# Third stage of a four-layer graph kernel: the softmax scale moves from the turned exponentials to the finished product

### What does this kernel compute?

```
Wh = einsum('bnf,of->bno', h, W)
att = (Wh @ a1)[:, :, None] + (Wh @ a2)[:, None, :]
att = _bn(att, g1, b1)
att = where(att >= 0, att, 0.2 * att)
att = _bn(att, g2, b2)
att = softmax(att, axis=2)
att = att * adj
h_prime = einsum('bij,bjo->bio', att, Wh)
h_prime = _bn(h_prime, g3, b3)
return elu(h_prime)
```

### What does the change do?

The turn back becomes a plain transpose by the identity, with no diagonal matrix, so it waits for the exponentials alone. VectorE takes the four reciprocals in one instruction, after all four chunks. A new step on TensorE, ahead of the product, multiplies each column of reciprocals, broadcast to a 128 x 128 weight, by the identity: every partition of bank 6 then holds the reciprocals of all 512 rows. ScalarE copies them to SBUF where it copied the product before. VectorE multiplies bank 7 by them as the product leaves PSUM, ahead of the four masks of the next batch; the statistics follow the masks.

```diff
-        diag = tzT
+        shares = tzT
@@ ScalarE
-            def product_out(t):
-                act.wait_ge(s_hp, t + 1)
-                if not (isinstance(t, int) and t == 0):
-                    act.wait_ge(s_hpst, 16 * t)
-                    act.wait_ge(s_hps, t)
-                act.copy(hpT[:], bank[7][:]).then_inc(s_hpe, 1)
-
-            def third(t, p, first, last):
+            def keep_shares(t, first):
+                act.wait_ge(s_rb, t + 1)
+                if not first:
+                    act.wait_ge(s_hpe, t)
+                act.copy(shares[:], bank[6][:]).then_inc(s_rc, 1)
+
+            def third(t, p, first, second, last):
                 for c in range(C):
                     act.wait_ge(s_mx, C * t + c + 1)
...
                 if not first:
-                    product_out(t - 1)
+                    keep_shares(t - 1, second)
                 if not last:
                     normed_all(t + 2, p)
@@ VectorE
-            def row_diag(t, c):
-
-                dve.wait_ge(s_ex, C * t + c + 1)
-                dve.reciprocal(rrec[:, c:c + 1], rsum[:, c:c + 1]).then_inc(s_rr, 1)
-                dve.wait_ge(s_rr, C * t + c + 1)
-                dve.tensor_scalar(diag[:, c * P:(c + 1) * P], ident[:], rrec[:, c:c + 1], None,
-                                  ALU.mult).then_inc(s_dg, 1)
+            def row_shares(t, first):
+
+                dve.wait_ge(s_ex, C * (t + 1))
+                if not first:
+                    dve.wait_ge(s_rb, t)
+                dve.reciprocal(rrec[:], rsum[:]).then_inc(s_rr, 1)
+
+            def product_out(t, first):
+
+                dve.wait_ge(s_hp, t + 1)
+                if not first:
+                    dve.wait_ge(s_hpst, 16 * t)
+                    dve.wait_ge(s_hps, t)
+                dve.wait_ge(s_rc, t + 1)
+                dve.tensor_tensor(hpT[:], bank[7][:], shares[:], ALU.mult).then_inc(s_hpe, 1)
...
-            def third(t, first, last):
+            def third(t, first, second, last):
 
                 for c in range(C):
                     row_max(t, c, first)
-                for c in range(C):
-                    row_diag(t, c)
                 if not last:
                     for c in range(2):
                         third_leaky(t + 1, c)
-                masked(t, 0)
-                masked(t, 1)
+                row_shares(t, first)
+                if not first:
+                    product_out(t - 1, second)
+                for c in range(C):
+                    masked(t, c)
                 if not first:
                     third_stats(t - 1)
-                masked(t, 2)
-                masked(t, 3)
@@ TensorE
-            def third_turn_back(t):
-                for c in range(C):
+            def third_turn_back(t, first):
+                for c in range(C):
+                    if c == 2 and not first:
+                        pe.wait_ge(s_rc, t)
                     if c == 3:
                         pe.wait_ge(s_pa, C * t + 1)
                     for k in range(C):
                         if c == 0:
-                            pe.wait_ge(s_dg, C * t + k + 1)
-                        ins = mm(bank[PB[c]][:, k * P:(k + 1) * P], PTs[k][:, c * P:(c + 1) * P],
-                                 diag[:, k * P:(k + 1) * P], True, True)
+                            pe.wait_ge(s_ex, C * t + k + 1)
+                        ins = pe.transpose(bank[PB[c]][:, k * P:(k + 1) * P], PTs[k][:, c * P:(c + 1) * P], ident[:])
                     ins.then_inc(s_pt, 1)
+
+            def shares_out(t):
+
+                pe.wait_ge(s_rr, t + 1)
+                pe.wait_ge(s_pa, C * t + 3)
+                for c in range(C):
+                    ins = mm(bank[6][:, c * P:(c + 1) * P], rrec[:, c:c + 1].broadcast_to((P, P)), ident[:], True, True)
+                ins.then_inc(s_rb, 1)
...
             with pe.Fori(1, B - 1) as t:
-                third_turn_back(t)
+                third_turn_back(t, False)
                 third_turn(t + 1, False)
+                shares_out(t)
                 third_product(t, False)
-            third_turn_back(B - 1)
+            third_turn_back(B - 1, False)
+            shares_out(B - 1)
             third_product(B - 1, False)
```

More of the change, by code:

```diff
@@ L391, in build @@
         s_rr = sem("s_rr")
-        s_dg = sem("s_dg")
+        s_rb = sem("s_rb")
+        s_rc = sem("s_rc")
         s_pt = sem("s_pt")
@@ L901, in _ @@
             normed_all(1, 1)
-            third(0, 0, True, False)
-            third(1, 1, False, False)
+            third(0, 0, True, False, False)
+            third(1, 1, False, True, False)
             with act.Fori(0, (B - 4) // 2) as i:
[L905 to L909, removed]
+                third(i * 2 + 2, 0, False, False, False)
+                third(i * 2 + 3, 1, False, False, False)
+            third(B - 2, 0, False, False, True)
+            third(B - 1, 1, False, False, True)
+            keep_shares(B - 1, False)
             act.wait_ge(s_st3, STAT3)
@@ L1326, in _ @@
                 third_leaky(0, c)
[L1327 to L1330, removed]
+            third(0, True, False, False)
+            third(1, False, True, False)
+            with dve.Fori(2, B - 1) as t:
+                third(t, False, False, False)
+            third(B - 1, False, False, True)
+            product_out(B - 1, False)
             third_stats(B - 1)
@@ L1658, in _ @@
             third_turn(0, True)
-            third_turn_back(0)
+            third_turn_back(0, True)
             third_turn(1, False)
+            shares_out(0)
             third_product(0, True)
             with pe.Fori(1, B - 1) as t:
-                third_turn_back(t)
+                third_turn_back(t, False)
                 third_turn(t + 1, False)
+                shares_out(t)
                 third_product(t, False)
-            third_turn_back(B - 1)
+            third_turn_back(B - 1, False)
+            shares_out(B - 1)
             third_product(B - 1, False)
```

### Where does the old version spend its time?

How to read it: one execution, slowest core, us unless ns; L and a number is a source line. 1 busy time by engine, 2 the same in 40 slices (tenths; PEclk the granted TensorE clock), 3 DMA queues, 4 the chain that set the end, 5 groups by cost and what they waited for, 6 DMA issues and landing times.

```text
span 888.3 us, 14912 instructions
## 1 busy us (share of the span) xinstructions
PE 809.6 (91%) x4371; PEld 610.8 (69%) x4371; DVE 695.9 (78%) x1852; ACT 441.6 (50%) x854; POOL 363.2 (41%) x419
## 2 busy tenths in 40 slices
PE   3699999999999999999999989474899999879995
PEld 1477687678678677778778768464677778556663
DVE  3748678779779779779779776799699999758986
ACT  0233333333343442443342442399788888368884
POOL 0124323323324324324423421101666666258996
PEclk9699999999999999999999999655699999969998
DMA  7020320320220220220221100260032324134422
GB/s 239 24 69 3 96 89 7 94 93 2 94 94 12 83 94 13 82 94 28 66 94 48 47 24 24 75 224 7 29 95 75 102 71 142 59 98 129 143 90 66
DMA packets 49166, 67.03 MB, mean 75 GB/s; under 512 B 3632, under 2 KB 21872, under 8 KB 49008
## 3 DMA queue, kind: packets, MB, share of 16 engines
q1 hardware_dynamic: 49136, 66.69, 23.2%
HBM read 49.86 MB, written 16.81 MB: 75 GB/s over the span
## 4 chain that ended last, share of the span: by engine, by line
PE 37%; issue 24%; DVE 18%; POOL 11%; ACT 8%; DMA 1%; POOLq 0%; DVEq 0%; SPq 0%; ACTq 0%
PE bank L1435 19%; PE wide L1435 6%; PE bank L1634 3%; ACT zT L861 2%; POOL c_lo L654 2%; POOL msg L660 2%; ACT AT L861 2%; PE bank L1439 2%; PE bank L1441 2%; PE bank L1440 2%; POOL xk L638 2%; PE bank L1445 2%; DVE AT L1110 1%; DVE Sx L1089 1%; DVE x2k L101 1%
## 5 line engine op out<-in xcount | busy, mean ns | idle before, releaser
L1439 PE MATMUL bank<-c_hi,conv_hi 128*128 128x256 f32 x416 | 122.1, 294 | 1.4 <-POOL c_lo L654 1.3
L1441 PE MATMUL bank<-c_hi,conv_lo 128*128 128x256 f32 x416 | 117.9, 283 | 0.0
L1440 PE MATMUL bank<-c_lo,conv_hi 128*128 128x256 f32 x416 | 117.5, 282 | 0.0
L1439 PEld LDWEIGHTS bank<-c_hi,conv_hi 128*128 128x128 f32 x416 | 79.3, 191 | 11.3 <-issue 7.1
L1440 PEld LDWEIGHTS bank<-c_lo,conv_hi 128*128 128x128 f32 x416 | 79.1, 190 | 0.7
L1441 PEld LDWEIGHTS bank<-c_hi,conv_lo 128*128 128x128 f32 x416 | 79.0, 190 | 0.0
L706 POOL TENSOR_SCALAR zT<-AT,c,d 128x512 f32<-128x512 f32 x64 | 56.6, 888 | 46.1 <-DVE AT L1279 23.4
L799 ACT ACTIVATE AT<-bank 128x512 f32<-128x512 f32 x48 | 27.1, 607 | 94.4 <-PE bank L1435 94.4
L1435 PE MATMUL bank<-adj,xk 128*128 (+1 forms) x128 | 59.6, 610 | 10.1 <-DMA adj<-adj_t 10.1
L87 POOL TENSOR_TENSOR na_y<-na_v,power 128x4 f32<-128x4 f32 x16 | 16.5, 1030 | 114.3 <-DVE na_v L81 114.3
L697 POOL TENSOR_TENSOR AT<-AT,hidT 128x512 f32<-128x512 f32 x32 | 40.7, 1272 | 48.1 <-ACT hidT L853 48.1
(11 more groups left out here) (298 smaller groups left out, 2303.9 us busy)
## 6 DMA issues: line engine op xcount, KB each, us to landing
adj<-adj_t SPq DMA_DIRECT2D x21, 1024.0 KB, 7.2
xk<-x_tok SPq DMA_DIRECT2D x16, 256.0 KB, 2.8
xT<-x_fm SPq DMA_DIRECT2D x16, 256.0 KB, 2.9
x_dram<-c1w SPq DMA_DIRECT2D x16, 256.0 KB, 2.0
wh_dram<-whk SPq DMA_DIRECT2D x16, 256.0 KB, 2.1
ebc<-ei_dram SPq DMA_DIRECT2D x16, 256.0 KB, 3.5
whk<-wh_dram SPq DMA_DIRECT2D x16, 256.0 KB, 2.7
hp_dram<-nT SPq DMA_DIRECT2D x16, 256.0 KB, 2.0
```

Of the source, the lines that this page charges most:

```text
L1439: pe.matmul(out_, w[0], x[0], start=start, stop=False)
L1440: pe.matmul(out_, w[0], x[1], start=False, stop=False)
L1441: return pe.matmul(out_, w[1], x[0], start=False, stop=stop)
```

### How long did it take before?

| | before |
|---|---|
| time, median of 3 runs | 889.79 us (889.73 to 890.17) |
| profiled execution, own time | 890.22 us |
| its span | 888.3 us |
| PE busy over the span | 809.6 us (91%) |
| DVE busy over the span | 695.9 us (78%) |
| ACT busy over the span | 441.6 us (50%) |
| POOL busy over the span | 363.2 us (41%) |

### Faster or slower?

New time over old: 0.9912, so faster.

| | before | after |
|---|---|---|
| time, median | 889.81 us | 882.02 us |
| lowest to highest of 4 runs | 889.73 to 890.17 | 881.35 to 882.40 |
| profiled execution, own time | 890.22 us | 881.35 us |
| its span | 888.3 us | 879.5 us |

The ratio is 0.9912, with a 95% interval of 0.9897 to 0.9928: 7.8 us faster. The profiled execution after is the fastest of its four, so the two spans lie 8.8 us apart.

The account below looks back on a forecast made before the run. A loop over TensorE and VectorE was to set the third-stage turn at 8.29 us, against 8.98. 0.69 us less over 14 turns (9.7), first batch 1.5 more, last batch paying 0.9: about 10.3 less, 879.5 us, between 876 and 885.

Parts of the forecast that it names:

- The price of a transpose: Third stage, turn back: as a plain transpose 16 records in 1.75 us instead of 32 in 3.57, saving 1.82 us.
- The spreading: Third stage, TensorE: spreading the reciprocals adds four fp32 products of 128 columns, eight records or 0.89 us a turn.
- The loop over two engines: Third-stage turn, TensorE and VectorE: scores turn, spreading, product, product out, first mask, last quarter back, about 0.25 hand-offs: 8.29 us.
- TensorE's own work: Third stage, per turn: TensorE's work without waits for other engines falls to about 8.05 us.
- the 14 turns: Third stage: each turn 0.69 us shorter, over 14 turns 9.7 us less.
- Two terms that cancelled: Two links of the third-stage turn: product 3.66 us (4.55 less 0.89), last quarter of the turn back 0.44 us.
- The way to the other side: Third stage: product leaves PSUM later, delaying next Wh load and masks; waits of 0.8 us, turns 9.1, 892 us; slower 0.08.
- the last batch: End of the third stage: the last batch pays the spreading in the open, 0.9 us more.
- the opening batch: Start of the third stage: the first batch gains some 1.5 us more, beyond the turns.

### Why was the prediction right?

The prediction was 879.5 us in a range of 876 to 885; the kernel took 882.02 us, 7.8 us less than before where 10.3 were forecast. What would set the time was named rightly. Two terms of the turn were each off by 0.2 us and cancelled, and one term came out near its forecast by luck.

**Main cause.** The turn back as a transpose takes half the records of the fp32 product with the diagonals (16 instead of 32, each 0.11 us apart), and TensorE was what set the turn before. With the turn back made an fp32 product by the identity again, and all else as changed, a turn went from 8.32 to 9.65 us and the kernel took 900.8 us, 1.35% more than before the change. Without the transpose the change would have been a loss. The shorter wait for VectorE's diagonals is not the main cause, but it has a part: the product and the first quarter of the turn back took 4.55 us in a row before and 4.33 in that run, so the wait was 0.22. In all the turn of 8.98 us loses 1.82 by the transpose and 0.22 by that wait, and gains 0.89 by the spreading of the reciprocals and 0.49 in which TensorE now waits for VectorE: 8.32.

**The price of a transpose.** The prediction took it from the turn of the scores, 1.75 us for 16 records, against 3.57 for the product with the diagonals. Where the chain holds the first three quarters of the turn back, in the kernel with the first mask moved ahead of the product out and the load of `Wh` issued early, they take 0.44 and 0.87 us, or 1.75 for all four without a wait; with the identity product the four took 3.57 (0.89, 1.79, 0.89). The step held. The Trainium skill, page "TensorE: Matmul & The Clock Gate", section "Terms", calls the transpose mode four times faster for fp32. These runs show a ratio of 2.04 for whole 128 x 128 blocks, 3.57 to 1.75; here the measurement decides.

**The spreading stands in the path.** The prediction charged its full 0.89 us to the turn, and the chain shows 0.89. With the spreading left out (and with it the division by the row sums), and the load of `Wh` issued early, the turn was 7.71 us instead of 8.32 and the kernel took 868.4 us. So the scale's new way gives back about a third of what the transpose gains, 0.61 of 1.82; it is not the full 0.89, as VectorE's product out then waits for ScalarE's copy. It also buys something: with the transpose alone put into the kernel before, VectorE still building the diagonals and the division by the row sums left out, the turn was 8.56 us on VectorE's queue and the kernel took 883.9 us. There only 0.42 of the transpose's 1.82 us show. Moving the scale takes four reciprocals and four diagonals from VectorE for one reciprocal and one multiply, and in spite of the spreading the turn is 0.24 us shorter for it.

**The loop over two engines.** The prediction named what would set the turn: turn of the scores, spreading, product, product out, first mask, last quarter of the turn back, in all 8.29 us. The chain after is that loop, link by link: 1.75, 0.89, 3.45, 0.23 to the product out, 0.60, 0.74 for the mask, 0.66 for the last quarter with its start, in all 8.32. That it is a loop and not TensorE's own work was shown by putting the first mask ahead of the product out and issuing the load of `Wh` early: 8.07 us a turn and 876.5 us. Of the 5.9 us between that trace's span and the changed kernel's, 3.0 stand in the 14 turns and 2.4 ahead of the third stage, where the two kernels are the same.

**Two terms that cancelled.** The prediction put the product at 3.66 us, which is 4.55 less a quarter of the turn back. The 4.55 held the 0.22 us of waiting for the diagonals, which the change removes, and the product took 3.45. It put the last quarter of the turn back at 0.44, and that took 0.66, as its first record is 0.22 slower behind the wait for the mask. So the sum is right to 0.03 us in part by luck, and TensorE's own work after the change is 7.83 us (1.75, 0.89, 3.44 and 1.75), not the 8.05 of the prediction.

**The way to the other side.** The prediction's strongest danger was that the product leaves PSUM later and the load of the next `Wh` with it, for turns of 9.1 us and 892 us in all. In the changed kernel no wait for that load stands in the turns. But with the product out put one mask later, and the load left behind it, the load came on the chain, TensorE waited 10.6 us for it over the third stage, a turn took 8.98 us on average, and the kernel 892.3 us, slower than before the change. So the danger is real. That the time is the 892 us named is chance: the turns are shorter than 9.1, and 3.5 us of the loss stand in the last batch, which took 17.2 us instead of 13.7.

**Where the missing 2.5 us are.** Terms of the sum, by the same instructions in both profiled executions: the opening batch gave 1.66 us (1.5 forecast), the last batch cost 0.88 (0.9 forecast), and the 14 turns gave 9.00 (9.7 forecast). The term mis-sized is the turn: 0.64 us less instead of 0.69, as the turns before were 8.96 us on average, not the 8.98 of the one turn read, and those after 8.32 instead of 8.29. For the opening batch the prediction gave no working, and its near match is luck: 2.80 us were gained ahead of the next turn of the scores, and 1.14 lost in it, which ran at a granted clock of 0.60 instead of 1.00. The third stage was also entered 1.08 us later, with slower first products at the start of the kernel and a lower granted clock soon after, which the change does not touch; with that the spans differ by 8.8. The last 1.1 us, between that and the medians' 7.8, come from which executions were profiled: the one before lies 0.4 us above its median, the one after, the fastest of four, 0.7 below.

### What carries over to other kernels?

An fp32 product by a diagonal is a transpose and a scale for the price of a product; where TensorE sets the pace, a plain transpose and the scale applied later, on the smaller result, is worth pricing, with the cost of bringing the scale into the right layout counted in full (0.89 us of the 1.82 gained here). After work has been taken from the engine that sets the pace, follow the new order around once as a loop over all engines, buffers included: here that named every link of the turn. Take waits out of the stretches that go into such a sum: a wait of 0.22 us hidden in one of them was offset here by another that nobody had counted. When the step that empties PSUM moves to a busy engine, look at the load that is issued behind it. Issuing that load when its buffer has been read, ahead of the store, made room for a better order.

### What did the runs show of the hardware?

Halving the records of the turn back about halved its time (3.57 to 1.75 us) at a granted clock of 1.00 in both, while the weight loads of the transposes took 0.14 us each against 0.19 for the fp32 products. The spreading, whose weights are one column read 128 times over, cost the same 0.11 us a record as a product with a full weight block. The quarter of the turn back that had waited for VectorE's mask took 0.66 us in the chains of three kernels, against 0.44 for one that had not waited. And the first eight product records of the kernel, the same instructions, took 5.73 us in one execution and 6.63 in another, by when the weight loads shortened from 0.33 to 0.19 us (14.4 and 15.7 us), though the longer one had started 0.44 us earlier.
